# Attention scores as 32-row tiles of queries and keys instead of whole-array products with keys spread over zero rows

**Profiler page.** One profiled execution on the slowest core, in us unless ns is written; L12 is line 12 of the kernel. 1 busy time (PEld: TensorE's weight loads), 2 busy tenths in 40 slices (PEclk: granted clock), 3 DMA queues, 4 the chain that ended last, 5 costly groups with the idle time before them and its releaser, 6 DMA issues.

```text
span 1019.5 us, 10814 instructions; the slowest of 8 cores (1010.8 to 1019.5 us)
## 1 busy us (share of the span) xinstructions
PE 889.8 (87%) x4192; PEld 497.5 (49%) x4209; DVE 464.8 (46%) x947; ACT 325.9 (32%) x488; POOL 97.1 (10%) x112
## 2 busy tenths in 40 slices
PE   6787888839999889998899797997799989778998
PEld 3587754513454435654445433785344445543443
DVE  1165532355972435651786163552323336833332
ACT  1253102103465304441455412442122235532221
POOL 0075300021000001000100000100100023100000
PEclk9777956658999788997999988998799997999999
DMA  7920000000000000000000002000000000000000
GB/s 194 286 63 1 2 0 1 1 0 0 1 1 1 1 0 1 2 1 1 1 1 1 0 1 82 2 1 1 1 0 1 0 1 1 1 2 0 1 0 10
DMA packets 10551, 16.85 MB, mean 17 GB/s; under 512 B 4034, under 2 KB 7108, under 8 KB 9988
## 3 DMA queue, kind: packets, MB, share of 16 engines
q1 hardware_dynamic: 10500, 16.16, 5.4%
HBM read 15.89 MB, written 0.26 MB: 16 GB/s over the span
## 4 chain that ended last, share of the span: by engine, by line
PE 65%; DVE 13%; issue 5%; ACT 4%; POOL 1%; POOLq 0%; ACTq 0%; DVEq 0%; PEldq 0%
PE banks L628 63%; DVE work L1442 4%; ACT work L1806 2%; ACT L1806 1%; PE banks L733 1%; POOL work L2125 1%; DVE hT L1322 0%; DVE delta L1698 0%; ACT sq L1806 0%; POOLq L591 0%; DVE ident_b L1781 0%; ACT km L1806 0%; PE banks L904 0%; DVE work L1577 0%; DVE qa L1459 0%
## 5 line engine op out<-in xcount | busy, mean ns | idle before, releaser
L1806 ACT ACTIVATE work<-banks 128x512 f32<-128x512 f32 (+8 forms) x266 | 177.7, 679 | 306.4 <-PE banks L628 299.4
L628 PE MATMUL banks<-work,weights 128*128 128x512 f32 (+3 forms) x440 | 220.9, 623 | 7.2 <-DVE work L1577 2.3
L1442 DVE TENSOR_REDUCE work<-banks 128x1 f32<-128x512 f32 (+5 forms) x256 | 132.3, 544 | 49.4 <-PE banks L628 48.0
L628 PE MATMUL banks<-delta 128*128 128x128 f32 (+7 forms) x700 | 121.4, 358 | 23.3 <-DVE delta L1670 7.9
L628 PEld LDWEIGHTS banks<-work,weights 128*128 128x128 f32 (+2 forms) x440 | 82.7, 197 | 109.7 <-issue 93.2
L628 PEld LDWEIGHTS banks<-delta 128*128 128x128 f32 (+2 forms) x700 | 91.8, 223 | 50.1 <-issue 29.9
L628 PE MATMUL banks<-km,qs 128*128 128x512 f32 (+5 forms) x256 | 100.9, 417 | 7.2 <-DVE work L1442 2.7
L1636 DVE TENSOR_TENSOR work<-work,banks 128x512 f32<-128x512 f32 x64 | 43.9, 687 | 122.2 <-ACT work L1806 122.2
L628 PE MATMUL banks<-zeros_b 128*128 128x512 bf16 (+2 forms) x360 | 89.1, 340 | 1.7 <-issue 1.0
L628 PE MATMUL banks<-hT,weights 128*128 128x512 f32 x156 | 85.8, 642 | 1.7 <-PEq L591 1.0
L628 PE MATMUL banks<-qa,km 128*128 128x512 f32 (+5 forms) x256 | 73.2, 372 | 0.6 <-DVE qa L1459 0.2
(11 more groups left out here) (240 smaller groups left out, 868.0 us busy)
## 6 DMA issues: line engine op xcount, KB each, us to landing
weights<-in_mo_gate SPq DMA_DIRECT2D x1, 2048.0 KB
weights<-in_mo_up SPq DMA_DIRECT2D x1, 2048.0 KB
weights<-in_mo_down SPq DMA_DIRECT2D x1, 2048.0 KB, 8.6
weights<-in_ff_w SPq DMA_DIRECT2D x1, 1024.0 KB
delta<-in_de_taps SPq DMA_DIRECT2D x1, 768.0 KB, 6.0
delta<-in_levels SPq DMA_DIRECT2D x1, 320.0 KB, 5.7
delta<-in_band_qk SPq DMA_DIRECT2D x1, 320.0 KB
delta<-in_band_kq SPq DMA_DIRECT2D x1, 320.0 KB
```

Of the source, the lines that this page charges most:

```text
L628: return pe.matmul(o, lhsT, rhs, start=start, stop=stop, skip_group_check=True)
L1442: dve.tensor_reduce(mx[:, g % 2, n:n + 1], s1[:, i % 2, 0:e - a], AX.X, ALU.max)\
L1806: return act.activation(o, i, fn, **k)
```

**Starting point.**

- profiled execution's own time, its span: 1021.32 us, 1019.5 us
- cores, first to last instruction: 1010.8 to 1019.5 us
- mean granted TensorE clock, cores: 0.879 to 0.887
- TensorE busy: 889.8 us (87%)
- VectorE busy: 464.8 us (46%)
- ScalarE busy: 325.9 us (32%)
- GpSimd busy: 97.1 us (10%)
- `km,qs` products (maxima): 256, 100.9 us busy
- `qa,km` products (pairs): 256, 73.2 us busy
- share of TensorE in the chain of waits: 65%

**Reference program.**

```python
scores = jnp.einsum('bhcd,bhsd->bhcs', qi, k) * scale
scores = jnp.where(mask, scores, jnp.finfo(scores.dtype).min)   # causal; none in the full one; +-16 keys in the band
p = jax.nn.softmax(scores, axis=-1)
out = jnp.einsum('bhcs,bhsd->bhcd', p, v)
x = x + _L0_attn_a_ref(_layernorm(x, axis=-1), ...)   # delta
x = x + _L0_ffn_ref(_layernorm(x, axis=-1), ...)      # full attention inside
x = x + _L0_attn_b_ref(_layernorm(x, axis=-1), ...)   # causal
x = x + _L0_ffn_ref(_layernorm(x, axis=-1), ...)      # full attention inside
x = x + _L1_attn_a_ref(_layernorm(x, axis=-1), ...)   # band
x = x + _L1_ffn_ref(...); x = x + _L1_attn_b_ref(...); x = x + _L1_ffn_ref(...)
```

**Modification.** The keys are no longer spread in the three kinds. Each score product of one head now takes the head's 32 rows of `ks` and of `qs` or `qa`; the copies to `km` by ScalarE and GpSimd, and the signals that told of them, are gone, and the first product of a group waits for the split keys themselves. The window attention keeps `km` as it was. Masks, fillers, order of work and buffers are unchanged. The hunk on the table of signals, which only drops `km_act` and `km_pool` of the three kinds, is left out here.

```diff
@@ -709,14 +709,14 @@
                 def score_for_max(i):
                     g, qt, j = i // (NT * J), i % (NT * J) // J, i % J
                     if i % (NT * J) == 0:
-                        pe.wait_ge(*due("km_act", 2 * (g + 1)))
-                        pe.wait_ge(*due("km_pool", 2 * (g + 1)))
+                        pe.wait_ge(*due("split_ready", 2 * (g + 1)))
                     if i >= 2:
                         pe.wait_ge(*due("max_done", i - 1))
                     o = s1[:, i % 2, :]
                     a, e = keys_of(kind, qt)
                     tile = slice(qt * P, (qt + 1) * P)
-                    m = mm(o[:, 0:e - a], qs[:, g, tile], km[:, g % 3, j, a:e], stop=(kind == "rope"))
+                    r = slice(32 * j, 32 * (j + 1))
+                    m = mm(o[:, 0:e - a], qs[r, g, tile], ks[r, g, a:e], stop=(kind == "rope"))
                     if kind == "causal":
                         m = mm(o[:, e - a - P:e - a], ident_b[:, :], mask_b["causal_qk"][:, :], start=False)
                     if kind == "band":
@@ -748,7 +748,8 @@
                     tile = slice(kt * P, (kt + 1) * P)
                     heads = [s2[:, p % 2, y, :] for y in range(2)]
                     for y, o in enumerate(heads):
-                        m = mm(o[:, a:e], km[:, g % 3, 2 * jp + y, tile], qa[:, g % 2, a:e], stop=(kind == "rope"))
+                        r = slice(32 * (2 * jp + y), 32 * (2 * jp + y + 1))
+                        m = mm(o[:, a:e], ks[r, g, tile], qa[r, g % 2, a:e], stop=(kind == "rope"))
                     for o in heads:
                         if kind == "causal":
                             m = mm(o[:, a:a + P], ident_b[:, :], mask_b["causal_kq"][:, :], start=False)
@@ -1914,12 +1915,6 @@
                 if kind == "rope":
                     act.wait_ge(*due("rope_in", 3))
                     f(kvc, six[2][0:64, :], ACT.Copy).then_inc(sig["kvc_done"], 1)
-                def spread_keys(g):
-                    act.wait_ge(*due("split_ready", 2 * g + 2))
-                    for j in range(2):
-                        rows = slice(32 * j, 32 * (j + 1))
-                        f(km[rows, g % 3, j, :], ks[rows, g, :].bitcast(F32), ACT.Copy).then_inc(sig["km_act"], 1)
-
                 for i in range(2 * G):
                     act.wait_ge(*due("proj_ready", i + 1))
                     if i >= 2:
@@ -1933,8 +1928,6 @@
                     else:
                         f(rounded[:, i % 2, :], bank, ACT.Identity, bias=late["split_cols"][:, 2:3])\
                             .then_inc(sig["t_ready"], 1)
-                    if i in (3, 5, 7):
-                        spread_keys(i // 2 - 1)
                 act.wait_ge(*due("v_ready", 1))
                 f(va[:, :, :, 0:HD].rearrange("p t h d -> p (t h) d"),
                   banks[:, VALUES_BANK, :].rearrange("p (n d) -> p n d", d=HD), ACT.Copy).then_inc(sig["va_ready"], 1)
@@ -1954,10 +1947,6 @@
                     f(pt[:, p % 4, :, a:e], s2[:, p % 2, :, a:e], ACT.Exp, scale=SCALE).then_inc(sig["p_ready"], 1)
                     if p >= steps and p % steps == 1:
                         take_context(p // steps - 1)
-                    if p == steps - 1:
-
-                        act.wait_ge(*due("s2_ready", steps))
-                        spread_keys(3)
                 take_context(G - 1)
                 if kind == "band":
                     act.wait_ge(*due("cl_proj", 2))
@@ -2142,15 +2131,7 @@
             def attend(kind):
                 if kind == "window":
                     return attend_window()
-                for g in range(G):
-                    pool.wait_ge(*due("split_ready", 2 * g + 2))
-                    if g == 3:
-
-                        pool.wait_ge(*due("s2_ready", steps_of(kind)))
-                    for j in range(2, J):
-                        rows = slice(32 * j, 32 * (j + 1))
-                        pool.tensor_copy(km[rows, g % 3, j, :], ks[rows, g, :].bitcast(F32)).then_inc(sig["km_pool"], 1)
-                        pool.wait_ge(*due("km_pool", 2 * g + j - 1))
+
             def route(kind):
                 pool.wait_ge(*due("r2_ready", 1))
                 pool.tensor_tensor(xT[:, :], xT[:, :], r2, ALU.add)
```

More of the change, by code:

```diff
@@ L238 @@
         rinv_ready=4, out_ready=1, rope_step=4, rope_done=2, split_ready=8, max_done=64, mx_step=4,
-        mst_ready=4, qa_ready=4, rc_step=4, rc_ready=4, cn_ready=4, kvc_done=1, t_ready=8, km_act=8,
-        va_ready=1, p_ready=32, cs_ready=4, km_pool=8),
+        mst_ready=4, qa_ready=4, rc_step=4, rc_ready=4, cn_ready=4, kvc_done=1, t_ready=8,
+        va_ready=1, p_ready=32, cs_ready=4),
     "route": dict(var_ready=2, rstd_ready=2, gate_ready=1, mid_ready=4, wT_ps=1, wbc_ready=8, expert_done=8, inverse_step=6,
@@ L245 @@
         out_ready=1, split_ready=8, max_done=64, mx_step=4, mst_ready=4, qa_ready=4, rc_step=4, rc_ready=4,
-        cn_ready=4, t_ready=8, km_act=8, va_ready=1, p_ready=32, cs_ready=4, km_pool=8),
+        cn_ready=4, t_ready=8, va_ready=1, p_ready=32, cs_ready=4),
     "attend band": dict(proj_ready=8, s1_ready=64, v_ready=1, mt_ready=4, s2_ready=32, pv_done=16, sums_ready=4, rinv_ready=4,
         cl_proj=3, cl_ps=4, out_ready=1, split_ready=8, max_done=64, mx_step=4, mst_ready=4, qa_ready=4,
-        rc_step=4, rc_ready=4, cn_ready=4, cl_step=11, t_ready=8, km_act=8, va_ready=1, p_ready=32,
-        cs_ready=4, cl_evac=3, cl_act=1, km_pool=8),
+        rc_step=4, rc_ready=4, cn_ready=4, cl_step=11, t_ready=8, va_ready=1, p_ready=32,
+        cs_ready=4, cl_evac=3, cl_act=1),
     "gate": dict(gate_ready=1, wT_ps=1, gate_step=19, w_ready=1, wT_ready=1, gate_act=2, wT_rounded=1),
```

**After the run.** Run time went up by 15.9%.

The changed kernel takes 1183.93 us (median of four runs) beside 1020.28 us before it, or 164 us more. One of the four runs, of 1202.54 us, was in the chip's slower state; without it the ratio is 1.1595, 95% interval 1.1572 to 1.1618. Forecast were 1036 us, at most 1062. The profiled execution took 1184.73 us, its span on the slowest core is 1182.9 us.

The account below looks back on a forecast made before the run. TensorE was taken to be close to the limit in all four attentions, VectorE too in the full ones. Causal +10, band +13 and +3, full stages -10 us gave +16 us: 1036 us, range 1006 to 1062.

Parts of the forecast that it names:

- The sum: Four attention loops: causal +10 us, band +13 and +3 us, the two full stages -10 us, in all +16 us.
- The emptying: Causal and band loops: the array empties between whole and tiled use, so a masked score costs some 0.2 us more.
- Tiles side by side: Tiles in different rows overlap, 84 ns each against 256 ns whole; in full attention the gain is capped near 5 us.
- The strongest way to the other side: Changing tiling costs next to nothing, causal and band pairs gain beside the full stages' 10 us: about 1002 us; faster 0.23.
- The copies: 64 of the 80 copies by ScalarE and GpSimd are removed; they lie mostly off the path.

**Why the prediction was wrong.**

Forecast were +16 us, likeliest 1036 and at most 1062 us; measured were 1183.93 us beside 1020.28 us. The direction was right, the size ten times too small.

**Main cause.** The granted clock of TensorE fell from 0.97 to 1.00 (2.4 GHz) to 0.56 to 0.60 (for the most part 1.2 GHz) in the four score loops, and they grew from 268.4 to 421.1 us. Score products that contract over 32 rows instead of 128 no longer keep the clock up, though one is as long (0.50 against 0.49 us at full clock) and as many columns stream. With all masks and fillers as 32-row tiles too, so that TensorE doesn't empty between them, the clock in the loops was still 0.57 to 0.59 and the kernel took 1108.73 us. With 72 of 128 rows and the array used whole it took 1051.76 us, and the clocks of the four loops (full, causal, full, band) were 0.83, 0.73, 0.83 and 1.00. With 128 rows, the same order of instructions and no copies either, it took 1015.08 us and kept clock 1.00. So some 90 of the 164 us come without any emptying between scores and masks; the other 75 us need the change between 32-row scores and whole masks and fillers, which lengthens the loops and in the band also takes the clock down.

**The step that failed.** The sum charged every product at the full clock of the kernel before and counted only microseconds per product. It had no term for the clock, and neither had the range. The profile before could have raised the question: the clock varies by stage there (tenths from 5 to 9), and the kernel spends filler products on zeros, under the name `stay_warm`, in these very loops. One of the prediction's own comparisons had the lower clock in it unseen. It set 32-row tiles of the delta stage at 84 ns each beside whole products at 256 ns, but the tiles ran at clock 1.00 and the 8 whole products at 0.50. Whole products of the same size at clock 1.00, in the same stage, took 136 ns (13 in 1.77 us). So tiles side by side gain less than the prediction read, and 256 against 136 ns was a price for half clock, there to be read.

**The emptying.** TensorE lets what it has in flight run out before it changes between the whole array and 32-row tiles. The prediction read 0.2 us per masked score from how far apart products start when whole and tiled use alternate. That size was right: at full clock it is 0.21 us, 0.08 into the tile and 0.13 out of it. The Trainium skill, TensorEngine Tiling (Array Packing), Key Properties, has the rule: "Mode switching requires drain". The trace agrees, with these 0.21 us. With all scores whole and a 32-row product of 16 columns behind each maxima product and each pair, against the same product with 128 rows, the causal loop grew by 15 to 20 us by core, where the forecast had 10 with nothing for pairs. The band loop, for which the forecast had 16 us, grew by 21 to 42 us, since the emptyings alone took the clock to between 0.91 and 0.62 there. That the short products of the band (144 and 160 columns) are the reason isn't shown.

**Tiles side by side.** That they overlap was right: two 32-row products of 512 columns took 0.79 us together, one alone 0.79 us at the same clock. But half clock took back more than the overlap gave: a full attention without masks, for which 5 us of gain were forecast, went from 72.4 to 101.0 us. The strongest way to the other side, 1002 us if changing use cost nothing, falls too: with masks and fillers tiled as well, and so without such changes between them and the scores, the kernel still took 1108.73 us.

**The copies.** That they lie mostly off the path was right: the kernel with 128 rows and no copies was 4 us faster than the one before, ratio 0.9957 (0.9928 to 0.9986).

**By loop.** "Rows" is the growth of a loop when scores, masks and fillers all have 32 rows, net of what the overlap gives; "emptying" is the growth by the added 32-row products alone. Full attention: +28.6 and +28.5 us, of which rows make 27.1 and 25.6. Causal: +46.3; rows 21.4, emptying 15 to 20. Band: +49.3; rows 16.5, emptying 21 to 42. The parts needn't add up, as each changes the clock at which the other is paid. The other 10.7 us lie outside the loops: 2.6 ahead of the first and 8.1 between and behind them. Their cause is open.

Not settled: at what use of the array the clock falls. No run here was made to find it, and where it is lost only in part, cores differ (with the emptying alone their spans were 1045.2 to 1071.7 us).

**What to carry to other kernels.**

Before a product is cut to fewer rows, ask what holds TensorE's clock in that stretch: zero rows that look wasted may be what keeps it at full speed, and half the clock costs more than running two tiles at once returns. Count how often whole and tiled products alternate; each change of use costs about 0.1 us at full clock here, and in the band loop the changes alone lost clock as well. Before two groups of rows are compared, read the granted clock of both. A forecast for such a change needs a rival in which the clock is at its lower level, priced from a stretch of the same profile that already runs there.

**What the runs showed of the hardware.**

- Rows count for the clock, not only products in flight: with 128, 72 and 32 rows in the score products, the rest of the order kept, the first full attention ran at 1.00, 0.83 and 0.58. In the changed kernel's causal loop TensorE was busy for 112.92 of 113.00 us, with its clock at 0.56; before it was busy for 64.78 of 66.70 us at 0.97. The Trainium skill, TensorE: Matmul & The Clock Gate, Terms, tells of a monitor that "watches PE busy-ness"; busy time as the profile counts it doesn't follow that here, where the busier loop is the one that lost the clock.
- It doesn't take tiles: 72 rows in whole use cost 37 us against 128 rows. Nor is it the numbers that are multiplied: in the kernel before 96 of the 128 rows of keys held zeros, and the full attention's clock was 1.00, as it was with 128 rows of real keys.
- A weight load of 32 rows and 128 columns is hardly shorter than one of 128 rows: at best 181 ns (changed kernel) against 186 ns (before).
- Added products of 16 columns over 128 rows, 96 in each of two stages, cost 4.1 us in the causal and 2.1 us in the band loop; with 32 rows 18.1 and 43.9 us (slowest core of each run).
